# A token stage moved into an unrolled attention, 128 tokens at a time

**Profiler page.** How to read it: one execution, slowest core, us unless ns; L and a number is a source line. 1 busy time by engine, 2 the same in 40 slices (tenths; PEclk the granted TensorE clock), 3 DMA queues, 4 the chain that set the end, 5 groups by cost and what they waited for, 6 DMA issues and landing times. The chain is left out here.

```text
span 4047.1 us, 177336 instructions
## 1 busy us (share of the span) xinstructions
PE 3370.2 (83%) x76680; PEld 2904.3 (72%) x76680; DVE 2355.8 (58%) x4401; ACT 1486.2 (37%) x1799; POOL 1093.1 (27%) x936
## 2 busy tenths in 40 slices
PE   6956999999899999999999999999995877599910
PEld 4535887778888777888877788887774766488800
DVE  5844666773566677166667536666722666466633
ACT  1311233446233344623334542334461322255511
POOL 1013311111322111232211133111101555422266
PEclk8977999999999999999999999999996766599955
DMA  4763100001210000310100031000006976333356
GB/s 121 210 154 99 38 24 27 23 23 56 84 31 30 23 23 13 99 46 28 29 21 24 23 106 43 23 23 23 11 9 102 171 141 125 107 116 116 113 166 179
DMA packets 275046, 285.87 MB, mean 71 GB/s; under 512 B 99208, under 2 KB 212716, under 8 KB 274156
## 3 DMA queue, kind: packets, MB, share of 16 engines
q1 hardware_dynamic: 248044, 214.34, 20.5%
q0 software_dynamic: 26240, 60.20, 5.4%
HBM read 165.64 MB, written 107.53 MB: 67 GB/s over the span
## 5 line engine op out<-in xcount | busy, mean ns | idle before, releaser
L758 ACT ACTIVATE att_pt<-att_ps 128x1024 f32<-128x1024 f32 x560 | 574.1, 1025 | 1206.2 <-PE att_ps L782 1206.2
L725 DVE TENSOR_TENSOR att_acc<-att_pm,att_acc 128x512 f32<-128x512 f32 x864 | 570.7, 688 | 351.0 <-PE att_pm L779 343.6
L733 DVE TENSOR_TENSOR att_acc<-att_pm,att_acc 128x512 f32<-128x512 f32 x1056 | 666.3, 685 | 146.2 <-PE att_pm L789 137.7
L779 PE MATMUL att_ps<-att_qx,table_x 68*128 68x64 f16 x8960 | 720.5, 194 | 0.3 <-issue 0.2
L782 PE MATMUL att_ps<-att_qz,table_z 128*128 128x64 f16 x8960 | 717.7, 193 | 0.4 <-issue 0.4
L761 ACT ACTIVATE att_pt<-att_ps 128x1024 f32<-128x1024 f32 x528 | 515.1, 1024 | 381.8 <-PE att_ps L789 380.5
L782 PEld LDWEIGHTS att_ps<-att_qz,table_z 128*128 128x128 f16 x8960 | 613.3, 98 | 0.4 <-issue 0.3
L779 PEld LDWEIGHTS att_ps<-att_qx,table_x 68*128 68x128 f16 x8960 | 610.6, 98 | 1.0 <-issue 1.0
L845 PE MATMUL att_po<-att_pt,att_vn 128*32 128x128 f32 x17408 | 590.1, 276 | 0.5 <-issue 0.3
L683 POOL DMA_DIRECT2D s_m<-att_mrow x64 | 35.3, 552 | 1817.5 <-DVE att_mrow L741 1790.7
L775 PE MATMUL att_pm<-att_qs,att_kn 113*128 113x64 f16 x8672 | 444.7, 195 | 52.0 <-POOL att_qx L668 45.0
(11 more groups left out here) (214 smaller groups left out, 4172.2 us busy)
## 6 DMA issues: line engine op xcount, KB each, us to landing
att_qe<-s_q SPq DMA_DIRECT2D x256, 128.0 KB
moe_xs<-s_h SPq DMA_DIRECT2D x71, 256.0 KB, 2.7
s_y<-moe_y SPq DMA_DIRECT2D x71, 256.0 KB, 2.1
s_v<-prj_vx SPq DMA_DIRECT2D x32, 512.0 KB, 3.7
att_vn<-s_v SPq DMA_DIRECT2D x64, 256.0 KB, 3.4
s_o<-att_on POOLq DMA_DIRECT2D x64, 256.0 KB, 3.2
att_qs<-s_q SPq DMA_DIRECT2D x128, 66.0 KB
prj_x<-in_x POOLq DMA_DIRECT2D x16, 512.0 KB, 4.6
```

What stands on the lines that cost most here:

```text
L725: dve.tensor_tensor(held, got, held, ALU.max).then_inc(mx_done, 1)
L733: dve.tensor_tensor(held, got, held, ALU.max).then_inc(mx_done, 1)
L758: act.activation(pt[:, k % 2, :, t * 64:t * 64 + 64].rearrange("p h (x c) -> p x h c", x=2), ps[t][:, :, :].rearrange("p x (h c) -> p x h ...
L779: last = pe.matmul(groups[:, :, g], keep["table_x"][:, y:y + P], qx[0:G * D + G, s, x * (XQ // G) + g], start=False, stop=(g == XQ // G - ...
```

**Starting point.**

| what | value |
|---|---|
| median of 3 runs | 4056.7 us (4050.87 to 4056.8) |
| profiled execution, its own time | 4048.82 us |
| its span | 4047.1 us |
| TensorE busy | 3370.2 us, 83% |
| VectorE busy | 2355.8 us, 58% |
| ScalarE busy | 1486.2 us, 37% |
| GpSimd busy | 1093.1 us, 27% |

**Reference program.**

```
h = layernorm(x) * (1 + ca) + sa
q, k, v = heads of h @ Wq + bq, h @ Wk + bk, h @ Wv + bv
logits = (q.k + q.rel_key[clip(j - i + 511, 0, 511)]) * scale   where j <= i
x = x + ga * ((softmax(logits) @ v) @ Wo + bo)
h = layernorm(x) * (1 + cb) + sb
probs = softmax(h @ gate_w.T + gate_b);  topi = the two best experts
out = sum over e of cw[e] * mlp_e(h)      # three layers 256x256, relu
x = x + gb * out                          # cw of the chosen: probs[..., 0], probs[..., 1]
```

**Modification.** The attention is unrolled over all 64 blocks, and the token work enters its order of steps as further users of the three PSUM banks: "norm" (transpose the heads back to tokens, divide), "back" and "out" (transpose, project, add the residual, statistics), "turn_h", and for every four blocks "logit" and "count". GpSimd computes the layer norm, with a power instead of ScalarE's root, and issues the scatters. The far products take both halves of the heads in one matmul with twice the columns, and a far maximum uses one bank at a time. The last phase keeps weights, tables and experts; it splits the weights with four buffers, and loads the residual during the experts. The core of the diff:

```diff
+        if 0 <= n - 1 < NBLK:
+            out += [(max(share, first + step), (kind, n - 1))
+                    for share, step, kind in ((0.15, 0, "norm"), (0.4, 0.07, "back"), (0.6, 0.14, "out"))]
+        if 0 <= n - 2 < NBLK:
+            out += [(0.75, ("turn_h", n - 2))]
+        if 0 <= n - 3 < NBLK and (n - 3) % JT == JT - 1:
+            out += [(0.3, ("logit", (n - 3) // JT))]
+        if 0 <= n - 4 < NBLK and (n - 4) % JT == JT - 1:
+            out += [(0.5, ("count", (n - 4) // JT))]
...
-        with eng.Fori(0, B - 1) as b:
-            batch(b, False, **parts)
-        batch(B - 1, True, **parts)
+        for n in range(-AHEAD, NBLK + TAIL):
...
             @block.gpsimd
+                def normalise(n):
+                    pool.wait_ge(var_done, n + 1)
+                    root(pool.tensor_tensor(r0[:, :], ve[:, :], halfway[:, :], ALU.pow))
...
+                    pool.tensor_scalar(row, x[:, n % 4], rstd[:, :], shift[:, :], ALU.mult, ALU.subtract).then_inc(h_step, 1)
+                    pool.wait_ge(h_step, n * 3 + 1)
+                    pool.tensor_tensor(row, row, keep["rows_b"][:, 1, b, :], ALU.mult).then_inc(h_step, 1)
+                    pool.wait_ge(h_step, n * 3 + 2)
+                    pool.tensor_tensor(row, row, keep["rows_b"][:, 0, b, :], ALU.add).then_inc(h_step, 1)
...
             @block.vector
+                    if kind == "norm":
+                        heads = full[:, :].rearrange("p (h r) -> p h r", r=2 * D)
+                        link(dve.reciprocal(rs[:, :], heads[:, :, D]))
+                        dve.tensor_tensor(at[:, :].rearrange("p (h d) -> p h d", d=D), heads[:, :, 0:D],
+                                          rs[:, :].unsqueeze(2).broadcast_to([P, H, D]), ALU.mult).then_inc(bank_done, 1)
...
+                    if kind == "out":
+                        dve.tensor_tensor(x[:, s], full[:, 0:E], x[:, s], ALU.add).then_inc(bank_done, 1)
+                        dve.wait_ge(bank_done, number + 1)
+                        dve.memset(tick[:, :], 0.0).then_inc(x1_done, 1)
+                        link(dve.bn_stats(stats[:, :], x[:, s]))
...
             @block.tensor
-                def far_scores(bank, i, j, e, h, c):
-                    s, rows = i % SLOTS, slice(64 * e, 64 * e + KM + 1)
-                    return pe.matmul(bank[:, c * P:(c + 1) * P], kn[rows, j, h, :], qs[rows, s, e, h, :],
-                                     start=True, stop=True, skip_group_check=True)
+                def far_scores(bank, n, j, r):
+                    s, rows = n % SLOTS, 64 + KM + 1
+                    for h in range(2):
+                        last = pe.matmul(bank[:, 2 * h * P:(2 * h + 2) * P].rearrange("p (e c) -> p e c", c=P), kn[0:rows, j, 2 * r + h, :],
+                                         qs[0:rows, s, :, 2 * r + h, :], start=True, stop=True, skip_group_check=True)
...
+                    if kind == "norm":
+                        pe.wait_ge(on_done, n + 1)
+                        for c in range(4):
+                            last = pe.transpose(full[:, c * P:(c + 1) * P], on[:, c, :], keep["ident"][:, :])
+                    if kind == "back":
+                        pe.wait_ge(bank_done, number_of[("norm", n)] + 1)
+                        for k in range(EH):
+                            last = pe.transpose(full[:, k * P:(k + 1) * P], at[:, k * P:(k + 1) * P], keep["ident"][:, :])
+                    if kind == "out":
+                        pe.wait_ge(wog_done, n // NB + 1)
+                        pe.wait_ge(bank_done, number_of[("back", n)] + 1)
+                        for k in range(EH):
+                            last = pe.matmul(full[:, 0:E], aT[:, k, :], wog[:, n // NB % 2, k, :], start=(k == 0), stop=(k == EH - 1))
...
 def phase_moe(nc, io, keep):
-    AHEAD = 2
+    NW = 4
-        w_f = a.sb("w_f", [P, 2, 3, EH, E])
+        w_f = a.sb("w_f", [P, NW, 3, EH, E])
...
+                    if t % 4 == 2 and t // 4 < NC:
+                        sp.dma_start(x[:, t // 4], xv[t // 4]).then_inc(x_in[t // 4], 16)
```

More of the change, by code:

```diff
@@ L43 @@
 EPS = 1e-5
+TL = 2 * P
+REGION = B * S + TL
 SCALE = D ** -0.5
@@ L465, in phase_attention @@
 def phase_attention(nc, io, keep):
-    AHEAD, SLOTS, NBUF = 2, 4, 3
+    AHEAD, SLOTS, NBUF, JT = 2, 4, 3, 4
     KM = 3 * D
     XQ, NG = P // 4, P // G
-    NP = NB * (NB + 1) // 2
-    first_pair = lambda i: i * (i + 1) // 2
+    NBLK = B * NB
+    RING = 2 * JT
     near = lambda i, j: i - j < NJ
-    home = lambda i: i % NB
+    pairs_before = lambda n: n // NB * (NB * (NB + 1) // 2) + n % NB * (n % NB + 1) // 2
+    last_pair = lambda n: pairs_before(n + 1) - 1
     def key_order(i):
-        js = list(reversed(range(home(i) + 1)))
-        close, distant = [j for j in js if near(home(i), j)], [j for j in js if not near(home(i), j)]
+        js = list(reversed(range(i + 1)))
+        close, distant = [j for j in js if near(i, j)], [j for j in js if not near(i, j)]
@@ L497, in phase_attention, with max_steps @@
[L497 to L509, removed]
-        skip = lambda *a: None
[L512 to L517, removed]
+    def max_steps(n):
+        i, out = n % NB, []
+        js = key_order(i)
+        for at, j in enumerate(js):
+            other = at and near(i, js[at - 1]) != near(i, j)
+            out += [("near" if near(i, j) else "far", n, j, x, None if at == 0 else x + 1 if other else 4) for x in range(4)]
+        return out + [("turn", n, 0, r, r + 1) for r in range(4)] + [("rows", n, 0, 0, 1)]
@@ new lines, in token_steps @@
+    def token_steps(n):
+        out = []
+        first = 2.4 / (3 * (n % NB + 1)) if n < NBLK else 0
+        if 0 <= n - 1 < NBLK:
[7 more added lines that the diff above has]
+            out += [(0.5, ("count", (n - 4) // JT))]
+        return out
@@ new lines, in phase_attention @@
+    TAIL = 4
+    plan, number = {}, 0
+    for n in range(-AHEAD, NBLK + TAIL):
+        maxima = max_steps(n + AHEAD) if n + AHEAD < NBLK else []
+        tokens = sorted(token_steps(n), key=lambda s: s[0])
+        line = sorted([((at + 0.5) / max(len(maxima), 1), 0, at, s) for at, s in enumerate(maxima)] +
+                      [(share, 1, at, s) for at, (share, s) in enumerate(tokens)], key=lambda s: s[:3])
+        plan[n], mine = [], []
+        for _, kind, at, s in line:
+            behind = None
+            if kind == 0:
+                behind = mine[at - s[4]] if s[4] else None
+                mine.append(number)
+            plan[n].append((number, behind, s[:4] if kind == 0 else s))
+            number += 1
@@ L518, in batch, with order @@
+    number_of = {s: m for steps in plan.values() for m, _, s in steps}
+    def order(score=None, weigh=None, bank=None, step=None):
+        skip = lambda *a: None
+        score, weigh, bank, step = (f or skip for f in (score, weigh, bank, step))
+        for n in range(-AHEAD, NBLK + TAIL):
+            step(n)
+            steps, done = plan[n], 0
+            places = 3 * (n % NB + 1) if 0 <= n < NBLK else 1
             for place in range(places):
                 j, part = place // 3, place % 3
-                k = first_pair(i) + j
@@ L521, in batch @@
[L521 to L528, removed]
-                done = upto
[L530 to L538, removed]
-        with eng.Fori(0, B - 1) as b:
-            batch(b, False, **parts)
-        batch(B - 1, True, **parts)
+                if 0 <= n < NBLK:
+                    k = pairs_before(n) + j
+                    if part < 2:
+                        score(n, j, k, part)
+                    elif j:
+                        weigh(n, j - 1, k - 1)
+                    elif n:
+                        weigh(n - 1, (n - 1) % NB, k - 1)
+                elif n == NBLK:
+                    weigh(n - 1, (n - 1) % NB, pairs_before(n) - 1)
@@ L543, in phase_attention @@
+                upto = len(steps) * (place + 1) // places
+                for number, behind, s in steps[done:upto]:
+                    bank(number, behind, *s)
+                done = upto
     with PhaseMemory(nc, "att") as a:
@@ L553, in phase_attention @@
         mx = a.sb("mx", [P, 2, H])
-        tick = a.sb("tick", [P, 3])
         mrow = a.sb("mrow", [H, 2, P], F16)
-        on = a.sb("on", [P, 2, 4, P])
-        minus = a.sb("minus", [D, HH * P], F16)
-        which = a.sb("which", [G, NG * H, G], F16)
+        on = a.sb("on", [P, 4, P])
+        minus = a.sb("minus", [D, P], F16)
+        which = a.sb("which", [G, H, G], F16)
+        wog, gbo = a.sb("wog", [P, 2, EH, E]), a.sb("gbo", [P, 2, E])
+        gw, gbias = a.sb("gw", [P, EH, NX]), a.sb("gbias", [P, NX])
+        before, ones = a.sb("before", [P, P]), a.sb("ones", [P, P])
+        x = a.sb("x", [P, 4, E])
+        rs, at, aT = a.sb("rs", [P, H]), a.sb("at", [P, E]), a.sb("aT", [P, EH, P])
+        stats, mv = a.sb("stats", [P, 6]), a.sb("mv", [P, 2])
+        tick, ve, r0, r1, halfway = (a.sb(n, [P, 1]) for n in ("tick", "ve", "r0", "r1", "halfway"))
```

(252 more changed lines are left out.)

607 lines of the change are left out of this document (187 added, 420 removed).

**After the run.** About level: a run takes 0.23% less time than it did.

| | before | after |
|---|---|---|
| median of 14 runs | 4056.68 us (4043.04 to 4064.22) | 4044.54 us (4041.57 to 4049.32) |
| ratio, 95% interval | | 0.9977 (0.9969 to 0.9985) |
| profiled execution's span | 4047.1 us | 4040.2 us |
| TensorE busy | 3370.2 us | 3454.0 us |
| VectorE busy | 2355.8 us | 2335.8 us |

The account below looks back on a forecast made before the run. The prediction took TensorE to be the limit inside the attention. Its terms, -377 + 230 + 90 - 60 + 77 - 10 = -50 us, gave 4005 us as likeliest, range 3905 to 4095.

Parts of the forecast that it names:

- the token work: TensorE inside the attention: transposes 78 us, projection some 53, logits and counts near 99, together 230 us added.
- the scatters: Only the last scatter was counted, in the tail behind the attention; no cost was given beside the attention.
- the far products: Attention: 16 matmuls of 128 columns become 8 of 256 on all rows; about +90 us over 264 far pairs.
- the far wait: Attention: a far maximum waits for one bank instead of two; 60 us off the 92.
- VectorE's chains: Statistics, top two and counts stand between bank-freeing evictions in the attention: 1.2 us new stall a block, 77 us.
- What goes away: Between attention and first expert matmul: some 472 us, of which 95 stay as a tail and about 377 go.
- the strongest way to a slower kernel: VectorE's chains and GpSimd's normalisation stall TensorE 3 us a block, far wait stays: about 4185 us; slower 0.26 overall.
- The end: Experts phase: perhaps 10 us gained from the residual loaded beside the experts.

**Why the prediction missed the size.**

The time was forecast at 4005 us, faster by 52; it came out faster by 12. The main cause: the stage behind the attention that worked through the tokens in 16 chunks was worth about 380 us, and the attention took nearly all of it back. 228 us are the token work on a TensorE that was already full. 156 us are lost because the indirect scatters, which the old stage issued when the attention was over, now starve TensorE beside them. With the scatters replaced by plain stores of as many rows the kernel took 3888.97 us in place of 4044.54; that run sent the rows to fixed places, with four stores more at the end, and changed nothing else.

The step that failed is a term that the forecast put at nothing: it counted the scatters only in the tail behind the attention, and beside the attention they cost 156 us. That the time is off by only 40 us is luck: three terms were too dear or too small a gain, the far products by 54 us, the far wait by 31 and VectorE's chains by 49, and hid most of it.

- **What goes away: right.** The forecast had 472 us between the old attention's end and the first expert matmul, of which 95 would stay. The old attention ended at 3055 us and the first expert matmul came at 3527.8; now the last weighing ends near 3434 us and that matmul comes at 3525.6. So 92 us stay and 380 go.
- **Token work on TensorE (transposes, projection, logits, counts): right in the sum, partly by luck.** The forecast had 230 us. With every token step issued twice the time rose by 228 us in one run. The parts agree less: doubled, the busy time of the transposes rose by 57 us, of the projection by 56, of logits and counts by 146, at a clock of 0.94 over the attention in place of 0.96; the forecast had 78, 53 and 99.
- **The far products (both halves of the heads in one matmul of 256 columns on all rows, in place of two of 128 on half of them): too dear.** The forecast took 90 us. Its own durations (16 times 49.6 ns against 8 times 117 ns, over 264 pairs) give 38 us for the scores or for the maxima, 75 us for both. With the score side alone put back, the time fell by 18 us, known to some 7, so both sides cost about 36, if the maxima's side is worth the same, which wasn't tried. What failed here was to compare durations of groups: a step from the full-height to the half-height form costs 0.09 us between starts, and the old form paid it wherever its eight matmuls of 0.33 us stood between other groups. The Trainium skill says in TensorEngine Tiling (Array Packing), Key Properties, that changing the tiling mode drains TensorE; by that rule the old form has such a price at each change, and the trace agrees (0.33 us from start to start in place of 0.24).
- **The far wait: larger than taken.** The forecast took off 60 us of the 92 us that far maxima waited for two free banks; with one bank at a time 1.4 us of it is left.
- **VectorE's chains (statistics, top two, counts): mis-sized.** The forecast gave them 77 us of new stalls and named VectorE and GpSimd's normalisation as the strongest way to a slower kernel. In fact TensorE's waits for VectorE in the attention fell from 175 to 111 us. Without those of the far maxima they rose from 83 to 110, by some 28 us, and the largest new one, for the copy of the heads, is 12 us.
- **The scatters: missing.** Of the some 150 us by which the attention stretch shrinks without the indirect form (345 to 3434 us against 345 to 3283 us), 80 us are idle time of TensorE (211 against 131 us) and 71 us are busy time (2878 against 2807 us), for which the lower clock (0.96 against 0.99 in these stretches) can account. Two scatters in each block, in place of eight in every fourth, took 3959.29 us: 85 of the 156 us came back, so over half of the price hangs on their standing in bursts.
- **The end: about right.** From the first expert matmul to the end the profile has 519 us before and 515 after, 5 us less, where 10 were forecast.

Put together: -380 + 228 + 36 - 91 + 156 - 5 = -56 us, and with the 28 us of new waits for VectorE -28. The measured -12 leaves about 16 us that these runs don't separate; 6 of them stand at the start, where the first score comes at 362.7 us instead of 357.1.

Why an indirect scatter starves TensorE stays open. Inside a burst TensorE waits for nothing that the profile shows and starts a few matmuls at a time with gaps of up to 1.1 us. It isn't the load on the DMA engines: eight plain stores moved the same 384 packets and 1.05 MB beside a TensorE that stayed full for 12 us. It fits a TensorE that runs out of instructions, and the queue of instruction packets moves nothing for 11 us, where it otherwise moves a packet every 5.6 us. But a TensorE that starts 119 matmuls and weight loads in that time, where a packet goes with 252, may need no new packet either, and beside the plain stores the queue moved only two in 12 us. The Trainium skill, in Runtime: NRT & Kernel Launch, Instruction fetch mechanics, says that an engine's instructions are refilled in blocks of 16 KiB through a DMA queue of its own, and that the cost of passing from one block to the next is mostly hidden. This case's trace agrees with the block (9.44 MB in 576 packets, 16.4 KB each) and, beside the plain stores, with "hidden" (one "issue" wait of TensorE's matmuls in the attention, 0.3 us). Whether the 10 us lost a burst (156 / 15) are lost in this refill no run here shows.

**What to carry to other kernels.**

Work moved beside a full engine costs its price there, as the token work cost TensorE 228 us; it pays only by what that engine waited before, so price it from the engine's own rows first. Before an indirect scatter is moved out of a stage of its own, look at what runs beside it: a dense stream of small matmuls lost 10 us more for each burst of eight than beside plain stores of the same bytes, and less when the scatters came in twos. When "issue" waits come up on a busy engine, look at what the other engines issue in the same stretch, and try a run without it.

**What the runs showed of the hardware.**

- Eight indirect scatters of 128 rows of 1 KB, 1.28 us apart, cut TensorE from 65 matmuls in 2 us to between 19 and 4, and the granted clock fell from 1.00 to 0.50 (2.4 to 1.2 GHz). Beside eight plain stores with the same 384 packets and 1.05 MB TensorE started 329 matmuls in 12 us, and the clock stayed at 1.00.
- A change from full-height to half-height matmuls cost 0.09 us from start to start; eight half-height ones of 128 columns took 0.33 us, four full-height ones of 256 columns 0.43 to 0.44 us.
